# Four weight subtractions on GpSimd in place of VectorE

**Profiler page.** How to read it: one execution, slowest core, us unless ns; L and a number is a source line. 1 busy time by engine, 2 the same in 40 slices (tenths; PEclk the granted TensorE clock), 3 DMA queues, 4 the chain that set the end, 5 groups by cost and what they waited for, 6 DMA issues and landing times.

```text
span 150.0 us, 3472 instructions
## 1 busy us (share of the span) xinstructions
PE 140.5 (94%) x1482; PEld 109.3 (73%) x1482; DVE 117.9 (79%) x122; ACT 67.0 (45%) x117; POOL 0.9 (1%) x7
## 2 busy tenths in 40 slices
PE   5939987998999999999999999999999999999991
PEld 5815565987888687868786878687868786888841
DVE  0979999999999999969996999789978996210032
ACT  4024984769815461545254524542454334431020
POOL 2000000000000000000000000000000000000000
PEclk9996997899999999999999999999999999999999
DMA  4999992000000020002000200020002000200004
GB/s 146 247 292 288 349 345 101 4 0 0 4 0 0 4 88 0 7 0 85 4 0 0 90 0 0 0 85 0 0 0 85 0 0 4 85 4 0 0 0 171
DMA packets 7349, 9.34 MB, mean 62 GB/s; under 512 B 638, under 2 KB 5958, under 8 KB 7338
## 3 DMA queue, kind: packets, MB, share of 16 engines
q1 hardware_dynamic: 6906, 8.21, 17.0%
q10 hardware_dynamic: 432, 0.96, 2.3%
HBM read 6.61 MB, written 2.56 MB: 61 GB/s over the span
## 4 chain that ended last, share of the span: by engine, by line
PE 86%; ACT 6%; DMA 5%; DVE 0%; issue 0%; SPq 0%; DVEq 0%
PE acc L436 44%; PE counts L414 16%; PE fin L471 10%; DMA w_place<-w 5%; PE acc L454 5%; PE fin L508 3%; ACT bits L342 3%; ACT w_parts L327 3%; PE acc L449 2%; PE acc L465 1%; PE counts L471 1%; PE acc L508 1%; PE fin L509 1%; DVE y L310 0%; PE acc L509 0%
## 5 line engine op out<-in xcount | busy, mean ns | idle before, releaser
L221 DVE TENSOR_TENSOR hot<-lows,digit 100x4096 bf16<-100x4096 bf16 x32 | 73.1, 2284 | 0.0
L436 PE MATMUL acc<-w_parts,bits 128*128 128x512 f32 x280 | 70.5, 399 | 0.0
L342 ACT ACTIVATE bits<-counts 128x640 fp32r<-128x640 f32 x64 | 42.3, 703 | 53.5 <-PE counts L414 53.3
L436 PEld LDWEIGHTS acc<-w_parts,bits 128*128 128x128 f32 x280 | 50.7, 188 | 9.6
L414 PEld LDWEIGHTS counts<-hot 100*128 100x128 bf16 x1024 | 29.5, 97 | 9.0 <-issue 7.4
L414 PE MATMUL counts<-hot 100*128 100x40 bf16 x1024 | 32.1, 181 | 1.1 <-ACT bits L342 1.1
L221 DVE TENSOR_TENSOR hot<-highs,digit 100x1280 bf16<-100x1280 bf16 x32 | 26.2, 818 | 0.0
L471 PE MATMUL fin<-w_s,hT 128*128 128x512 f32 (+1 forms) x56 | 16.4, 432 | 0.0
L471 PEld LDWEIGHTS fin<-w_s,hT 128*128 128x128 f32 x56 | 9.3, 190 | 6.3 <-issue 5.7
L327 ACT ACTIVATE w_parts<-w_place 128x1024 fp32r<-128x1024 f32 x10 | 10.6, 1062 | 7.1 <-DMA w_place<-w 7.1
L257 DVE TENSOR_TENSOR y<-fin,b_s 128x625 f32<-128x625 f32 x7 | 5.7, 810 | 10.2 <-PE fin L471 10.2
(11 more groups left out here) (31 smaller groups left out, 41.3 us busy)
## 6 DMA issues: line engine op xcount, KB each, us to landing
w_place<-w SPq DMA_DIRECT2D x10, 512.0 KB, 10.2
out<-y SPq DMA_DIRECT2D x7, 312.5 KB, 2.4
w_s<-w ACTq DMA_DIRECT2D x1, 625.0 KB, 4.2
b_s<-b ACTq DMA_DIRECT2D x1, 312.5 KB, 8.3
ids_i<-ids SPq DMA_DIRECT2D x1, 300.0 KB
out<-y SPq DMA_DIRECT2D x1, 256.0 KB, 2.0
ids_i<-ids SPq DMA_DIRECT2D x2, 50.0 KB
out<-y SPq DMA_DIRECT2D x1, 56.5 KB, 1.9
```

What stands on the lines that cost most here:

```text
L221: last = nc.vector.tensor_tensor(hot[:, step, :, at:at + n].rearrange("m b (v w) -> m b v w", w=2), digits[:, rows, :].unsqueeze(2).broadc ...
L342: nc.scalar.activation(rows.rearrange("p k (x b) -> p k x b", x=2), counts[:, step % COUNT_SLOTS, :, 0:ROWS_PER_BANK * HI] .rearrange("p x ...
L436: last = nc.tensor.matmul(acc[:, half * BANK:(half + 1) * BANK], bits[:, half, k, :], w_parts[:, k].rearrange("p x d -> p (x d)"), start=( ...
```

**Starting point.**

| What | Value |
|---|---|
| Time, median of 3 runs (lowest to highest) | 151.47 us (150.31 to 151.83) |
| The profiled execution: its own time, its span | 151.74 us, 150.0 us |
| Busy: TensorE, VectorE, ScalarE, GpSimd | 140.5, 117.9, 67.0, 0.9 us |
| Subtractions on VectorE (line 241) | 7, mean 1218 ns, first at 31.4 us, last at 44.7 us |
| TensorE's waits for other engines, whole span | ScalarE 4.6 us, GpSimd 1.7 us, VectorE none |
| VectorE's first idle time after 24 us | 0.26 us, before 52.50 us |

**Computes.**

```
bipr = zeros((1024, 5001)); bipr[row, x[row, :]] = 1; bipr = bipr[:, :-1]
h = bipr @ W1.T + b1        # 5000 -> 256, float32
y = h @ W2.T + b2           # 256 -> 625
```

**Change tried.** GpSimd makes the low parts of chunks 6 to 9, after it has made its constants. It waits for the same two things as VectorE did: the chunk is rounded, and the first tile has multiplied it whole. VectorE keeps chunks 3 to 5. TensorE waits for the new semaphore for the four chunks.

```diff
-DVE_CHUNKS = [c for c in range(CHUNKS) if c not in PE_CHUNKS]
-DVE_SPLITS = [[3, 4, 5], [6, 7], [8, 9], []]
+POOL_CHUNKS = [6, 7, 8, 9]
+DVE_CHUNKS = [c for c in range(CHUNKS) if c not in PE_CHUNKS + POOL_CHUNKS]
+DVE_SPLITS = [[3, 4, 5], [], [], []]
...
+            for c in POOL_CHUNKS:
+                ks = slice(c * CHUNK_HI, (c + 1) * CHUNK_HI)
+                pool.wait_ge(w_high_ready, c + 1)
+                pool.wait_ge(w1_used, WHOLE_CHUNKS.index(c) + 1)
+                nc.gpsimd.tensor_tensor(w_parts[:, ks, 1, :], w1_s[:, ks, :],
+                                        w_parts[:, ks, 0, :].bitcast(f32), ALU.subtract)\
+                    .then_inc(w_low_pool, 1)
...
                 dve.wait_ge(w_high_ready, c + 1)
-                if c in WHOLE_CHUNKS:
-                    dve.wait_ge(w1_used, WHOLE_CHUNKS.index(c) + 1)
                 nc.vector.tensor_tensor(w_parts[:, ks, 1, :], w1_s[:, ks, :],
...
+                elif c in POOL_CHUNKS:
+                    pe.wait_ge(w_low_pool, POOL_CHUNKS.index(c) + 1)
```

More of the change, by code:

```diff
@@ L127, in recommender @@
         w_low_dve = sem("w_low_dve")
+        w_low_pool = sem("w_low_pool")
         w1_used = sem("w1_used")
```

**Effect.** Run time went up by 1.8%.

The kernel became slower: 153.93 us, median of 10 runs (153.2 to 156.05), against 151.65 us for the kernel before, median of 10 runs. The ratio is 1.0177, 95% interval 1.0124 to 1.023, or about 2.7 us of 151.65. The ratio compares fast executions with fast ones and is therefore not the quotient of the two medians (1.015): three of the ten times after, 155.93 to 156.05 us, are of a slower state that an execution can fall into. The profiled execution took 154.68 us, with a span of 152.9 us.

What follows compares the result with a forecast made beforehand. The prediction took TensorE to bound the kernel where the change acts, from 44 us on. Zero saved and zero added gave 151.7 us, likeliest unchanged, with a range of 150.2 to 153.7 us.

Steps and rivals of the forecast that it cites:

- TensorE bounds this stage: From 44 us on, TensorE never waits for VectorE, so taking 4.7 us of subtractions off VectorE takes nothing off the path.
- 5.1 us for each subtraction: Chunks 6 to 9: GpSimd has 20.6 us for four subtractions, so being two or three times slower costs nothing.
- Zero saved and zero added: Whole kernel: VectorE's shed 4.7 us saves nothing and GpSimd's slower subtractions add nothing, so 151.7 us, likeliest unchanged.
- The slower case: VectorE stands still during each 2.4 us GpSimd subtraction; fourth one-hot group late, kernel ends at 153.9 us; chance 0.25.

**Why the prediction was wrong.**

The main cause: each of GpSimd's four subtractions stopped VectorE for its own 2.2 us. VectorE shed 4.7 us of work and stood still for 8.75 us in the profiled execution. TensorE reads VectorE's one-hot rows of tile 2 in four groups of 32 rows; the first two came 6.8 and 6.7 us later (44.75 and 50.05 us, against 37.95 and 43.36). TensorE, which bounds the kernel before, began to read the second group at 50.11 us in place of 47.21: 2.9 us later, the whole difference of the two spans. With the four subtractions left out and nothing else for GpSimd to do, the kernel took 152.0 us, beside 151.88 us before the change. With GpSimd writing zeros for about as long, and reading nothing, it took 151.99 us. With four GpSimd subtractions added to the kernel before, where TensorE uses no result of theirs, it took 157.58 us.

- The prediction held that TensorE bounds this stage, so that work taken off VectorE is worth nothing: right for the kernel before. With VectorE relieved and GpSimd idle, VectorE idled 1.17 us more ahead of its third group and 3.1 us more behind its fourth, and the time stood. What it did not see is that the change makes VectorE the bound, up to 50 us.
- It held that GpSimd has 5.1 us for each subtraction, so that its slowness costs nothing. The first half was right: it needed a mean of 3.24 us, and TensorE never waited for a low part made by it. The second half was not, as a hold lasts as long as GpSimd's work, 2.2 us where VectorE's own subtraction takes 1.18.
- "Zero saved and zero added": the zero added is the step that failed. Beyond GpSimd's own deadlines it gave its subtractions no price beside VectorE. They cost VectorE 2.18, 2.23, 2.17 and 2.17 us.
- The slower case, given a chance of one in four, named this mechanism and a loss of 2.4 us, at 153.9 us, just outside the stated range of 150.2 to 153.7; the ratio gives about 2.7 us. That the two sizes are so close is partly luck: it set all 4.7 us of shed work against four holds of 2.4 us and looked at the third and fourth groups. In the profiled execution the holds fell on the first and second, where nothing or only one pair, 2.35 us, had been shed by then, and where TensorE lost the time.
- Which groups are hit is known for that one execution only. GpSimd began at 34.12 us in it, as TensorE was early. Where it began later, at 35.92 us with four subtractions added and at 39.05 us with two moved, the first hold came behind the second group. The other executions of the changed kernel were not traced.

The Trainium skill ("SBUF — State Buffer", "Who interferes with whom") says that a VectorE instruction with two SBUF inputs contends with a GpSimd instruction that reads SBUF, and not with one that only writes it, and that the loser waits for a whole instruction. The traces agree for VectorE: one-hots of 2.28 us became 4.51 beside subtractions, and stayed at 2.29 beside writes. GpSimd waited longer than one instruction where VectorE worked without a pause: some 4.6 us of 6.80 with two subtractions moved, through five of VectorE's instructions. The Trainium skill ("GPSIMD Engine Reference", "2.1 Instruction dispatch") puts two-input work at about 2.5 cycles per element, at the 1.2 GHz of its "1. Specifications"; an estimate from it is 1024 × 2.5 / 1.2 = 2.13 us, and the holds of 2.17 to 2.23 us agree. The subtraction of a tile from itself, added to the kernel before, was quicker: the shortest took 1.89 us from start to end, so there the measurement decides.

**What to carry to other kernels.**

Before work moves from VectorE to GpSimd, ask whether both would read SBUF at the same time: here each moved subtraction took 1.18 us off VectorE and stopped it for 2.2 us. An engine that TensorE never waits for has only so much time to spare at each of its results; compare the end of every group, the first ones too, with its first reader, and set against a delay only what is shed ahead of that group. A small dose can look free: two subtractions moved gave a ratio of 1.0028, four gave 1.0177.

**What the runs showed of the hardware.**

GpSimd did not get its first turn between VectorE's back-to-back two-input instructions. With two chunks moved, its first subtraction took 6.80 us, of which some 4.6 us, beyond the 2.2 us of work, were spent waiting; with the four added to the kernel before, it took 9.48 us. These times include its wait. In both, VectorE was slowed only from about 43.9 us on, behind the first instruction that reads one of its inputs from PSUM (the sum of `acc` and `h_high`). With all four moved, GpSimd began at 34.12 us, VectorE came to a one-input instruction at 35.01 us, and that was the first one held; from then on even the step from one two-input instruction to the next was held. That the instruction with fewer SBUF inputs opens the way fits the three traces; no run tested it by itself.

With GpSimd writing zeros, two of VectorE's one-input integer instructions grew, from 0.22 and 0.23 us to 0.59 and 0.98 us. The one-hots behind them began only 0.37 us later for it.
